# A vector-quantising megakernel: the residual of the split tokens made by TensorE and ScalarE, and the schedule of the code search laid out anew

### Which function is being tuned?

```python
def _L1_conv_ref(x, embeddings):
    flat = x.reshape(-1, D)
    y_sq = jnp.sum(flat * flat, axis=1, keepdims=True)
    e_sq = jnp.sum(embeddings * embeddings, axis=0)
    sim = jnp.einsum('nd,dk->nk', flat, embeddings)
    distances = y_sq + e_sq - 2.0 * sim
    codes = jnp.argmin(distances, axis=1)
    return jnp.take(embeddings.T, codes, axis=0).reshape(input_shape)

x = x + _L0_conv_ref(_gn(x), L0_conv_weights1, L0_conv_weights2)
x = x + _L1_conv_ref(_gn(x), L1_conv_embeddings)
```

### What does the change do?

- The low half is no longer a VectorE subtraction. TensorE forms it in a PSUM bank (identity times Y in fp32, plus minus the identity times the high half in 16 bits), and ScalarE copies it to 16 bits. The two come behind tiles 3 and 7 and take a turn in the ring of the two banks of the odd scores. `place(k)` counts the turns.
- The steps of group g+3 on TensorE move from tiles 4 to 7 and 14 to tiles 1, 2, 4, 5 and 12, and `inverse_h` from tile 15 to tile 9. ScalarE's and VectorE's small steps are hung behind other tiles, and GpSimd's `finish` goes behind gather 15 and no longer behind gather 14.
- In the DMA queue the transposes of the tokens are issued ahead of the loads of x and modes.
- The variance is read from a copy in SBUF and no longer from PSUM.

```diff
--- before.py
+++ after.py
...
 TA = 8
+LOW = (3, 7)
 HT = (slice(0, NT // 2), slice(NT // 2, NT))
...
+def place(k):
+    return k + sum(k > at for at in LOW)
+def low_place(h):
+    return LOW[h] + 1 + h
 
...
         mhalf = sb("mhalf", [P, B])
+        nid = sb("nid", [P, P], F16)
         avg_all = sb("avg_all", [P, P])
...
         delta2, ve, rs, rr, rrn, nb = (small[:, n:n + 1] for n in range(6))
-        mean1 = sb("mean1", [P, 2])
+        mean1 = sb("mean1", [P, 2, 2])
         YS = sb("YS", [P, NT, 2 * D], F16)
...
             sem("b_" + n) for n in "y yl sc rl ttr mi p red dot sel pr fin".split())
+        b_ls = sem("b_ls")
         turned = [[sem(f"turned{h}{n}") for n in range(2)] for h in range(2)]
...
             load_modes(Group(0, 3))
+            load_modes(Group(0, 4))
             for h in range(2):
...
                 for r in range(U):
-                    if Group(i, r + 5).exists():
-                        load_x(Group(i, r + 5))
-                    if Group(i, r + 4).exists():
-                        load_modes(Group(i, r + 4))
                     if Group(i, r + 1).exists():
...
                             copy_yh(Group(i, r + 1), h)
+                    if Group(i, r + 5).exists():
+                        load_x(Group(i, r + 5))
+                    if Group(i, r + 5).exists():
+                        load_modes(Group(i, r + 5))
                     if Group(i, r - 1).exists():
...
                     need(pe, b_t, g.n + 1)
-                    need(pe, b_ve, g.n)
+                    need(pe, b_delta2, g.n)
                     hold(pe, "pe", g.n)
...
+            def low_sums(g, h):
+                need(pe, b_y, g.n + 1)
+                hold(pe, "pe", g.n)
+                need(pe, b_rl, NT * (g.n - 1) + LOW[h])
+                hold(pe, "pe", g.n)
+                low = bank[4 + low_place(h) % 2][:].rearrange("p (k d) -> p k d", d=D)
+                nc.tensor.matmul(low, ident[:], Y[:, g.buf4, HT[h]], start=True, stop=False)
+                nc.tensor.matmul(low, nid[:], YS[:, HT[h], 0:D], start=False, stop=True).then_inc(b_ls, 1)
 
...
                 need(pe, b_ttr, n - 3)
-                need(pe, b_rl, n - 1)
+                one = Group(g.i, g.r + 1)
+                if one.exists() and place(k) - 2 in (low_place(0), low_place(1)):
+                    hold(pe, "pe", g.n)
+                    need(pe, b_yl, 2 * one.n + int(place(k) - 2 == low_place(1)) + 1)
+                elif place(k) - place(k - 1) == 2:
+                    hold(pe, "pe", g.n)
+                    need(pe, b_rl, n)
+                else:
+                    hold(pe, "pe", g.n)
+                    need(pe, b_rl, n - 1)
                 for rows, tile, codes in ((P, t1, eh), (D + 3, t2, el)):
                     for e in range(2):
-                        last = nc.tensor.matmul(bank[4 + k % 2 if e else k % 4][:], tile[0:rows, g.buf2, k],
+                        last = nc.tensor.matmul(bank[4 + place(k) % 2 if e else k % 4][:], tile[0:rows, g.buf2, k],
                                                 codes[0:rows, e], start=rows == P, stop=rows != P)
...
                 for r in range(U):
-                    g, three, four = Group(i, r), Group(i, r + 3), Group(i, r + 4)
+                    g, one, three, four = (Group(i, r + n) for n in (0, 1, 3, 4))
                     for k in range(NT):
                         scores(g, k)
+                        if one.exists() and k in LOW:
+                            low_sums(one, LOW.index(k))
                         if three.exists():
+                            if k == 1:
+                                add_x(three, 0)
+                            if k == 2:
+                                inverse_w(three, 0)
                             if k == 4:
-                                add_x(three, 0)
+                                add_x(three, 1)
                             if k == 5:
-                                inverse_w(three, 0)
-                            if k == 6:
-                                add_x(three, 1)
-                            if k == 7:
                                 inverse_w(three, 1)
-                            if k == 14:
+                            if k == 12:
                                 statistics(three)
-                        if four.exists() and k == 15:
+                        if four.exists() and k == 9:
                             inverse_h(four)
...
                 statistics(Group(0, r))
+                if r == 0:
+                    low_sums(Group(0, 0), 0)
+                    low_sums(Group(0, 0), 1)
             inverse_h(Group(0, 3))
...
                 hold(act, "act", g.n)
-                nc.scalar.copy(mean1[:, g.buf2:g.buf2 + 1], conv[:, 0, 0:1])
+                nc.scalar.copy(mean1[:, g.buf2], conv[:, 0, 0:2])
                 nc.scalar.activation(delta2, conv[:, 0, 0:1], ACT.Square, scale=-1.0,
...
                 need(act, b_rr, g.n + 1)
-                nc.scalar.activation(nb, mean1[:, g.buf2:g.buf2 + 1], ACT.Identity, scale=rrn).then_inc(b_nb, 1)
+                nc.scalar.activation(nb, mean1[:, g.buf2, 0:1], ACT.Identity, scale=rrn).then_inc(b_nb, 1)
 
...
 
+            def low_half(g, h):
+                need(act, b_ls, 2 * g.n + h + 1)
+                low = bank[4 + low_place(h) % 2][:].rearrange("p (k d) -> p k d", d=D)
+                nc.scalar.copy(YS[:, HT[h], D:2 * D], low).then_inc(b_yl, 1)
...
                 need(act, b_ttr, n - 3)
-                nc.scalar.activation(R[:, k % 4], bank[4 + k % 2][:], ACT.Relu).then_inc(b_rl, 1)
+                nc.scalar.activation(R[:, k % 4], bank[4 + place(k) % 2][:], ACT.Relu).then_inc(b_rl, 1)
+            summed = (10, 11, 11, 12, 13, 13, 14, 14)
 
...
                 for r in range(U):
-                    g, before, one, two, three = (Group(i, r + n) for n in (0, -1, 1, 2, 3))
+                    g, before, one, two, three, four = (Group(i, r + n) for n in (0, -1, 1, 2, 3, 4))
                     for k in range(NT):
                         relu(g, k)
-                        if before.exists() and k in (10, 12, 13, 14):
-                            for n in range(2):
-                                sum_product(before, NT - TA + 2 * (10, 12, 13, 14).index(k) + n)
+                        if one.exists() and k in LOW:
+                            low_half(one, LOW.index(k))
+                        if before.exists():
+                            for n, at in enumerate(summed):
+                                if at == k:
+                                    sum_product(before, NT - TA + n)
                         if one.exists():
...
                                 high_half(one)
-                            if k == 2:
+                            if k == 1:
                                 normalise(one)
-                        if two.exists():
+                        if two.exists() and k == 4:
+                            scale_of(two)
+                            bias_of(two)
+                        if three.exists():
+                            if k == 6:
+                                take_x(three)
                             if k == 8:
-                                scale_of(two)
-                            if k == 8:
-                                bias_of(two)
-                        if three.exists():
-                            if k == 1:
-                                take_t(three)
-                            if k == 9:
-                                take_x(three)
-                            if k == 11:
                                 square_sum(three)
-                            if k == 15:
+                            if k == 12:
                                 delta2_of(three)
+                        if four.exists() and k == 9:
+                            take_t(four)
 
...
                     normalise(Group(0, 0))
+                    low_half(Group(0, 0), 0)
+                    low_half(Group(0, 0), 1)
+            take_t(Group(0, 3))
             body_b(0)
...
             dve.wait_ge(consts_in, 16 * len(consts))
+            then(V.tensor_scalar(nid[:], ident[:], -1.0, None, ALU.mult))
             dve.sem_inc(ids_ready, 1)
...
                 hold(dve, "dve", g.n)
-                V.scalar_tensor_tensor(ve, conv[:, 0, 1:2], EPS, delta2, ALU.add, ALU.subtract).then_inc(b_ve, 1)
+                V.scalar_tensor_tensor(ve, mean1[:, g.buf2, 1:2], EPS, delta2, ALU.add, ALU.subtract).then_inc(b_ve, 1)
 
...
 
-            def low_half(g, h):
-                need(dve, b_y, g.n + 1)
-                hold(dve, "dve", g.n)
-                V.tensor_tensor(YS[:, HT[h], D:2 * D], Y[:, g.buf4, HT[h]], YS[:, HT[h], 0:D],
-                                ALU.subtract).then_inc(b_yl, 1)
...
 
-                before, one, three = (Group(g.i, g.r + n) for n in (-1, 1, 3))
+                before, three = Group(g.i, g.r - 1), Group(g.i, g.r + 3)
                 slot = 2 * k + at
```

(27 more changed lines are left out.)

### What does the profiler show before the change?

How to read it: one execution, slowest core, us unless ns; L and a number is a source line. 1 busy time by engine, 2 the same in 40 slices (tenths; PEclk the granted TensorE clock), 3 DMA queues, 4 the chain that set the end, 5 groups by cost and what they waited for, 6 DMA issues and landing times. The chain is left out here.

```text
span 8261.2 us, 134399 instructions
## 1 busy us (share of the span) xinstructions
PE 6773.9 (82%) x24080; PEld 2539.8 (31%) x24080; DVE 6906.3 (84%) x19564; ACT 4404.0 (53%) x11681; POOL 4839.5 (59%) x4614
## 2 busy tenths in 40 slices
PE   7987888888878887877788888888778887888886
PEld 3465223222222222222222222232222222222222
DVE  7751988888888888888888888888888988888887
ACT  2322555555555555555555555555555555555554
POOL 0000666666666666666666666666666666666665
PEclk9997887787888878888887888878888888888887
DMA  7986555555555555555555555555555555555553
GB/s 258 309 220 127 123 122 120 118 119 118 119 121 124 123 117 118 118 119 119 118 118 118 122 122 121 119 122 119 118 119 118 122 122 120 119 118 121 117 121 92
DMA packets 1138911, 1073.60 MB, mean 130 GB/s; under 512 B 702944, under 2 KB 843040, under 8 KB 1138144
## 3 DMA queue, kind: packets, MB, share of 16 engines
q1 hardware_dynamic: 924640, 651.61, 31.4%
q0 software_dynamic: 196608, 411.30, 23.0%
q10 hardware_dynamic: 16896, 4.20, 0.3%
HBM read 722.32 MB, written 143.01 MB: 105 GB/s over the span
## 5 line engine op out<-in xcount | busy, mean ns | idle before, releaser
L994 POOL DMA_INDIRECT arena<-table,idx x4096 | 4061.0, 991 | 2605.2 <-issue 1527.2
L680 ACT ACTIVATE arena<-bank 128x512 f32<-128x512 f32 x4096 | 2433.5, 596 | 3251.9 <-PE bank L521 1897.5
L521 PE MATMUL bank<-eh,t 128*128 128x512 f16 x8192 | 2997.1, 454 | 1321.2 <-issue 556.0
L879 DVE CUSTOM_DVE_ANT_0 arena<-bank,arena 128x512 f32<-128x512 f32 x4096 | 2768.8, 676 | 465.1 <-ACT arena L680 244.2
L521 PE MATMUL bank<-el,t 67*128 67x512 f16 x8192 | 2981.5, 451 | 0.0
L889 DVE FIND_INDEX8 idx<-mx,arena 128x8 uint32<-128x512 f32 x4096 | 2797.5, 683 | 0.0
L521 PEld LDWEIGHTS bank<-eh,t 128*128 128x128 f16 x8192 | 681.9, 109 | 3449.0 <-issue 2027.5
L521 PEld LDWEIGHTS bank<-el,t 67*128 67x128 f16 x8192 | 927.0, 113 | 1353.5 <-issue 673.2
L1001 POOL TENSOR_TENSOR X<-X,arena 128x1024 f32<-128x1024 f32 x256 | 605.7, 2366 | 14.5 <-DVE arena L920 8.2
L500 PE MATMUL conv<-X,ident 128*128 128x512 f32 x1024 | 594.1, 664 | 5.7 <-ACT Ts L616 5.7
L505 PE MATMUL conv<-iw,Ts 64*128 64x512 f32 x1024 | 582.6, 649 | 0.0
(11 more groups left out here) (102 smaller groups left out, 3610.1 us busy)
## 6 DMA issues: line engine op xcount, KB each, us to landing
X<-x SPq DMA_DIRECT2D x512, 512.0 KB, 4.4
y<-X SPq DMA_DIRECT2D x256, 512.0 KB
t<-t SPq DMA_DIRECT2D x512, 128.0 KB
arena<-table,idx POOLq DMA_INDIRECT x4096
arena<-w SPq DMA_DIRECT2D x12, 2048.0 KB, 22.7
arena<-w SPq DMA_DIRECT2D x64, 128.0 KB, 3.1
t<-YS SPq DMA_TRANSPOSE x512
spec<-Fs SPq DMA_DIRECT2D x256, 16.0 KB, 3.6
```

The source lines that it names most:

```text
L521: last = nc.tensor.matmul(bank[4 + k % 2 if e else k % 4][:], tile[0:rows, g.buf2, k], codes[0:rows, e], start=rows == P, stop=rows != P)
L680: nc.scalar.activation(R[:, k % 4], bank[4 + k % 2][:], ACT.Relu).then_inc(b_rl, 1)
L879: V.tensor_tensor_reduce(out=Fm[:, k % 4], in0=bank[k % 4][:], in1=R[:, k % 4], scale=1.0, scalar=-3.0e38, op0=ALU.add, op1=ALU.max, accum ...
L994: G.indirect_dma_start(out=q[:, g.buf2, k], out_offset=None, in_=table, in_offset=bass.IndirectOffsetOnAxis(ap=idx[:, g.buf2, k, 0:1], axis=0)
```

### What were the times without the change?

| | before |
|---|---|
| median of 3 runs | 8277.49 us |
| profiled execution, its time | 8263.07 us |
| profiled execution, its span | 8261.2 us |
| PE (TensorE) busy | 6773.9 us (82%) |
| DVE (VectorE) busy | 6906.3 us (84%) |
| ACT (ScalarE) busy | 4404.0 us (53%) |
| POOL (GpSimd) busy | 4839.5 us (59%) |
| two low halves per group (L895, DVE) | 374.7 us in 512 instructions |
| granted TensorE clock, whole run | 0.83 of full |

### Did it help?

The kernel now needs 6.6% more time.

The change made the kernel slower. It took 8808.84 us (median of 9 runs, 8788.93 to 8834.63) against 8264.82 us for the kernel before, timed again beside it (10 runs). The ratio is 1.0658, with a 95% interval of 1.0637 to 1.068.

A forecast was written before the change was run, and what follows sets the result against it. It took TensorE to become the bound, at 27.6 us busy a group against VectorE's 26.5. With gaps and waits a group was about 28.3 us, 0.9 less; times 256, 230 us off, so 8050 us, range 7830 to 8300.

The forecast's parts named there:

- VectorE does 1.5 us less a group: In stage B, two subtractions of 0.75 us leave VectorE, 1.5 us a group off its 25.3 us busy.
- The waits for gathers and for the choice go: On VectorE, most of 0.85 us a group waiting for gathers and 0.56 us for the choice was expected to go.
- TensorE gets 3.2 us longer and becomes the bound: In stage B, added identity products raise TensorE's busy time to 27.6 us a group, above the 26.5 us VectorE would allow.
- VectorE's waits for scores grow by half of what is freed: VectorE's waits for scores, 1.75 us a group, grow by about half of the some 2.7 us freed on its side.
- The strongest way to the other side: Low sums in the odd scores' ring stop the next tile's scores: 0.4 us more a group, 8380 us; chance of slower 0.13.

### Why was the prediction wrong?

I had forecast a faster kernel, 8050 us in a range of 7830 to 8300, with a group 0.9 us shorter. It took 8808.84 us, and by the traces a group became 2.26 us longer.

**The main cause.** The new schedule made the kernel slower, in a kernel whose VectorE no longer subtracts; the low sums by themselves cost little. By the new schedule I mean all that the change moved: the places of the steps on the engines, the order of the DMA queue, and the copy that the variance is read from. As ratios to the kernel before:

| | ratio |
|---|---|
| low sums alone, old schedule | 1.0145 |
| new schedule alone, VectorE still subtracting | 1.0169 |
| new schedule, most of the low half left out, no low sum | 1.0555 |
| the whole change | 1.0658 |

With the low sums in both kernels the new schedule costs 5.1% (1.0658 / 1.0145). With the new schedule in both, the low sums cost 1.0% over leaving most of the low half out (1.0658 / 1.0555). The 5.1% is not the price of the new places as such: with the subtractions kept they cost 1.7%, and the two parts measured one by one multiply to 1.032 only. About half of the loss comes only when the two stand together.

The traces show where it falls. Once a group or a little more often, the scores of a tile reach ScalarE some 3 to 4 us after the profile's modelled end of their matmuls, with ScalarE free and TensorE idle meanwhile and its clock often at the half level afterwards. I call the sum of this per group the lateness. Before, 3.20 of 4.24 us fell at tiles 15 and 0, where VectorE had settling steps left to do. After, 3.63 of 4.91 us fell at tiles 8 to 11, and VectorE's waits for scores there rose from 0.59 to 3.94 us a group. With the low sums alone the lateness stayed at tiles 15 and 0 (3.28 of 3.50 us), and the waits at tiles 8 to 11 were 0.45 us. The place is not the whole of it: with the new schedule and the subtractions kept, 3.40 us of lateness fell at tiles 9 to 12, and VectorE waited for only 1.27 us there.

**Step by step.**

- *VectorE does 1.5 us less a group.* The work went, but its busy time fell only from 25.3 to 24.2 us, and the kernel did not get faster by it: VectorE stood idle for 7.12 us a group where it had 3.81. In the new schedule a VectorE that did less even went with a slower kernel (1.0555 with the short subtractions, 1.0169 with the full ones).
- *The waits for gathers and for the choice go.* The first went in full (145.8 us in 5000 us, to none). The second did not: the part that ScalarE released, from which I forecast, was 96.5 us in 171 groups and became 83.6 us in 159, 0.56 and 0.53 us a group. With all that released it the choice waited 1.05 us a group before and 0.67 after. Here the size was off.
- *TensorE gets 3.2 us longer and becomes the bound.* This failed. Its busy time rose by 1.7 us a group (from 23.8 to 25.5 over 5000 us), and it isn't busier as a share (82% and 81%). In the kernel before, two more fp32 products a group left the time as it was (1.0023, 0.9997 to 1.0049), while the clock of the run rose from 0.83 to 0.873; with the fp32 product taken out of the changed kernel, 1.0544 was left of 1.0658. I had added up durations and allowed for less clock alone; in the changed kernel it stayed at 0.83.
- *VectorE's waits for scores grow by half of what is freed*, so by some 1.4 us of 2.7. This is the step that turned the sign. They grew from 1.84 to 6.45 us a group, by 4.6 us. I derived the growth from TensorE's load alone, read the moved steps only for the waits that they remove, and never asked what stands where in the group: at which tiles the scores come late, and whether VectorE has work there.
- *The strongest way to the other side* was that the low sums, taking turns in the ring of the odd scores' two banks, hold up the next tile's scores, for 8380 us in all. It had the right sign, but nothing shows this to be the loss. With the low sums in the ring and the old schedule the kernel took 1.0145 times the time before, so all that they cost there is 1.5%. With the new schedule and the low sums moved into another bank, behind tiles 8 and 10, it took 1.0656 times, the same as the changed kernel. As the sums changed their place with their bank, a small cost of the ring isn't excluded.

**Rivals that the runs excluded.** ScalarE's two copies, added to the new schedule with most of the low half left out: no difference (1.055 with, 1.0555 without). The fetches of TensorE's loop code, 288 of 16 KB against 25: the low sums alone in the old schedule had them at 1.0145, and the kernel without the fp32 product lacked them at 1.0544. Separate wait instructions on TensorE: the changed kernel still took 1.0589 with 88 fewer of them in the loop body.

**What stays open.** Which of the moved steps moves the late scores was not isolated; `inverse_h` is ruled out, as they stayed at tiles 8 to 11 with it four tiles later. The order of the DMA queue was not tried by itself, nor was the old schedule with the low half left out, which would show what relieving VectorE does alone. Why the scores are late at all, in every kernel here, is not known: the semaphore is recorded some 3 to 4 us after the modelled end of the matmuls, mostly after a stretch at full clock with TensorE busy. DMA traffic is no common sign of it: over the late times the packets of the queue with the loads, transposes and stores took 5% of the DMA engines' time before and 37% after, where their means in the same groups are 26% and 24%. And why the new schedule lost 3.8% more (1.0555 / 1.0169) when VectorE's subtractions were made short was not settled; the lateness rose from 5.49 to 6.14 us a group, which is told, not explained.

### What carries over to other kernels?

Where in-order engines pace each other in a ring, the sum of busy times doesn't forecast a new layout: make a table of the waits by position in the loop, from the trace, and look at which positions still have other work for the waiting engine. Try the part of a change that moves work to another engine and the part that lays the schedule out anew separately and together: here the moved work cost 1.5% alone and the new schedule 1.7% alone, but 6.6% came of both. And don't count less work on one engine as time gained: VectorE did 1.1 us a group less and stood idle 3.3 us more.

### What did the runs show of the hardware that was not expected?

- Adding two fp32 products a group to TensorE (2.4 us at the 1.2 us that one took in the kernel before) raised the granted clock from 0.83 to 0.873; the kernel took 1.0023 times the time before (0.9997 to 1.0049). With the low sums alone in the old schedule the clock was 0.895 over the run, and time at half clock fell from 10.25 to 6.09 us a group.
- Scores whose matmuls were issued in their normal rhythm reached ScalarE late (4.61 and 6.57 us after it was free in the two gaps shown), by over 1.5 us 1.2 to 1.3 times in a group of 29 to 31 us. In the changed kernel 89% of the falls of the granted clock had scores over 1.5 us late within the 7 us ahead of them, 66% in the kernel before.
- A VectorE subtraction of 128x512 with both inputs in SBUF took 2.38 us when it began 0.53 us into a GpSimd addition of 2.36 us, and 0.67 us alone.
